# Expert weights cast in DRAM during the projections, expert rows gathered onto the bias instead of scattered, output loads by POOL's queue

**Profiler page.** The page is one execution under the profiler, slowest core; times in us unless marked ns, Lnnn a source line. Parts: engine busy times, 40 slices in busy tenths (PEclk is TensorE's granted clock), DMA queues, the critical chain, the costliest instruction groups (busy, mean ns, idle before and its releaser), DMA issues.

```text
span 1202.2 us, 20904 instructions; the slowest of 8 cores (1191.0 to 1202.2 us)
## 1 busy us (share of the span) xinstructions
PE 963.0 (80%) x5784; PEld 350.3 (29%) x5784; DVE 706.9 (59%) x1077; ACT 641.7 (53%) x791; POOL 480.3 (40%) x368
## 2 busy tenths in 40 slices
PE   1839999999969744566999899899899717998885
PEld 1314444444434311111233233233232202222222
DVE  2547989899844624345755344444344617678884
ACT  3344654644533123345665566576666817777680
POOL 2324655645689500000032232333232106556666
PEclk9969999999999855557899899899999959999998
DMA  9964562627636999999457677676676995553322
GB/s 190 219 190 108 174 191 82 201 71 193 159 73 121 149 214 222 239 211 227 139 104 168 137 147 166 136 166 150 146 173 141 154 329 208 180 162 141 141 97 79
DMA packets 90553, 195.23 MB, mean 162 GB/s; under 512 B 15096, under 2 KB 51064, under 8 KB 85072
## 3 DMA queue, kind: packets, MB, share of 16 engines
q1 hardware_dynamic: 73504, 137.22, 38.5%
q0 software_dynamic: 16656, 55.91, 27.6%
q10 hardware_dynamic: 288, 0.79, 0.2%
HBM read 152.73 MB, written 66.40 MB: 182 GB/s over the span
## 4 chain that ended last, share of the span: by engine, by line
PE 40%; DMA 28%; DVE 8%; issue 8%; SPq 6%; ACT 5%; POOL 3%; DVEq 0%; ACTq 0%; POOLq 0%
PE ps L815 9%; DMA ysum<-s_sb,s_sidx 9%; PE ps L927 8%; PE ps L944 6%; DMA ysum<-s_early,s_sidx 6%; PE ps L861 6%; PE ps L997 5%; DMA kvsp<-s_sb 5%; DMA ysum<-s_sb 4%; PE ps L960 4%; ACT s_sb L1182 3%; DVE s_sb L1510 2%; DMA s_sb<-kvsp 2%; DVE s_we L1310 2%; DMA ysum<-s_early 1%
## 5 line engine op out<-in xcount | busy, mean ns | idle before, releaser
L1182 ACT ACTIVATE s_sb<-ps 128x1024 bf16<-128x1024 f32 (+3 forms) x442 | 394.6, 932 | 212.3 <-PE ps L927 209.7
L927 PE MATMUL ps<-s_sb 64*128 64x512 bf16 (+3 forms) x1248 | 204.5, 384 | 118.8 <-DVE s_sb L1527 41.8
L944 PE MATMUL ps<-s_sb 128*64 128x512 bf16 (+3 forms) x1248 | 192.7, 393 | 5.6 <-DVE s_sb L1512 1.9
L815 PE MATMUL ps<-s_we 128*128 128x512 bf16 x768 | 177.4, 386 | 8.0 <-DVE s_sb L1356 6.4
L997 PE MATMUL ps<-s_we,s_sb 128*128 x624 | 173.9, 391 | 3.5 <-issue 1.2
L1512 DVE TENSOR_TENSOR s_sb<-s_sb 128x1024 bf16<-128x1024 bf16 (+3 forms) x198 | 140.6, 710 | 21.0 <-DVE s_sb L1507 0.5
L927 PEld LDWEIGHTS ps<-s_sb 64*128 64x128 bf16 x1248 | 52.3, 95 | 271.4 <-issue 267.7
L1510 DVE CAST s_sb<-ps 128x1024 bf16<-128x1024 f32 x70 | 85.4, 1221 | 77.9 <-PE ps L927 77.2
L861 PE MATMUL ps<-s_we 128*128 128x512 bf16 x512 | 124.2, 400 | 6.6 <-DVE s_we L1310 6.6
L1726 POOL TENSOR_TENSOR s_sb<-s_we 128x512 bf16<-128x512 f32 x64 | 80.3, 1276 | 77.4 <-DVE s_we L1310 77.0
L1310 DVE SCALAR_TENSOR_TENSOR s_we<-ps,s_bkT,s_we 128x512 f32<-128x512 f32 x128 | 87.5, 743 | 37.0 <-ACT s_sb L1153 27.2
(11 more groups left out here) (128 smaller groups left out, 1004.1 us busy)
## 6 DMA issues: line engine op xcount, KB each, us to landing
s_we<-x SPq DMA_DIRECT2D x48, 512.0 KB, 10.7
s_we<-we POOLq DMA_DIRECT2D x16, 1024.0 KB, 14.4
s_sb<-kvsp SPq DMA_DIRECT2D x8, 2048.0 KB, 10.1
s_sb<-kvsp SPq DMA_DIRECT2D x8, 1536.0 KB, 10.5
s_we<-rope SPq DMA_DIRECT2D x8, 1024.0 KB, 10.9
kvsp<-s_sb SPq DMA_DIRECT2D x32, 256.0 KB
kvsp<-s_sb SPq DMA_DIRECT2D x16, 512.0 KB, 4.9
s_sb<-kvsp SPq DMA_DIRECT2D x8, 1024.0 KB, 15.3
```

The costliest lines, as they stand in the source:

```text
L815: mm = E.matmul(ptri[n % 3][:, eo * 512:(eo + 1) * 512], w[c // 4][:, c % 4 * D + ki * 128: c % 4 * D + ki * 128 + 128], xnT[g % 2][:, ki ...
L927: mm = E.matmul(bank(slot[i][0] + u)[:, off:512], kv[n][64 * u:64 * u + 64, at:at + 128], qT[n % 4][64 * u:64 * u + 64, off:512], start=Tr ...
L944: mm = E.matmul(pz[64 * u:64 * u + 64, off:512], kv[n][:, at + u * 64:at + u * 64 + 64], pat[i % NPAT][:, u * 512 + off:(u + 1) * 512], st ...
L1182: E.activation(both_heads(pat[i % NPAT], off), pair(i, off), AF.Square).then_inc(s_act, 1)
```

**Starting point.**

| what | before |
|---|---|
| time, median of 3 | 1198.87 us (1197.73 to 1201.01) |
| profiled execution, time / span of its slowest core | 1203.78 / 1202.2 us |
| busy PE, DVE, ACT, POOL | 963.0, 706.9, 641.7, 480.3 us |
| software queue / main hardware queue | 55.91 MB, 27.6% of 16 engines / 137.22 MB, 38.5% |
| HBM read, written | 152.73, 66.40 MB |
| 600 to 700 us: PE busy, granted clock | 95.45 us, 0.97 |
| 700 to 820 us | 114.77 us, 0.97 |
| 820 to 900 us | 74.57 us, 0.98 |
| 900 to 1000 us | 64.61 us, 0.83 |
| idle before bias copies, 380 to 600 us, put down to bias stores | DVE 45.7 us; ACT 42.6 + 14.0 us |
| chain that ended last, at 966.97 us | 21.44 us, DMA s_sb<-kvsp |
| POOL in the last 300 us, one row block | 1.39 + 2.46 + 2.47 us, and 2.35 us for the sum |

**Reference program.**

```python
x = L0_attn_x                                   # (4, 4096, 1024) f32
xn = layernorm(x)
# attention: 16 heads of 64, no softmax
q = rope(rmsnorm(split(xn @ Wq.T + bq))); k = rope(rmsnorm(split(xn @ Wk.T + bk)))
v = split(xn @ Wv.T + bv)
pattern = square(einsum('bqhd,bkhd->bhqk', q, k) / 64) * causal
s = xn + einsum('bhqk,bkhd->bqhd', pattern, v).reshape(B, S, 1024) @ Wo.T
# mixture of 8 experts, the best 2 of each row
logits = xn @ gate_w.T + gate_b
g12 = softmax(top2(logits))                     # other experts weigh 0
f = sum over e of g12[e] * (xn @ expert_w[e] + expert_b[e])
out = x + s * silu(f)
```

**Modification.** The expert weights are cast from DRAM to DRAM (we to we_bf) by POOL's queue while the projections run, three blocks in a group of 512 rows from the second on; SyncE's queue loads them as bf16, four blocks at the end of the projections and twelve in groups 1 to 23. Expert tiles are planned from group 46 on. Each is stored as it is (yslots, in slot order). The bias tiles come last (groups 206 to 224 and between the output tiles) and stay in SBUF in y1; two gathers with add put the rows of the first and second expert onto them. POOL's queue issues these gathers and the first loads of x and z for the output. The layouts of wv, we and kvsp are cut so that one packet is 2 or 4 KB where it was up to 16 KB.

```diff
-B_FROM, B_TO = 1, 56
-CH_FROM, CH_TO = 66, 204
-O_FROM, O_TO = 226, 316
+CH_FROM, CH_TO = 46, 204
+B_FROM, B_TO = 206, 224
+O_FROM, O_TO = 222, 316
 ROWS_IN = 12
...
     wk_d = dt("wk", [C2, 128, D], F32, kind="ExternalInput")
-    wv_d = dt("wv", [2, 128, KI * 512], F32, kind="ExternalInput")
+    wv_d = dt("wv", [2, 4, 128, KI * 128], F32, kind="ExternalInput")
     wo_d = dt("wo", [C2, 128, D], F32, kind="ExternalInput")
-    we_d = dt("we", [2 * KI, 128, NE * 512], F32, kind="ExternalInput")
+    we_d = dt("we", [2 * KI, 4, 128, NE * 128], F32, kind="ExternalInput")
     gw_d = dt("gw", [KI, 128, NE], F32, kind="ExternalInput")
...
     qsp_d = dt("qsp", [C2, 128, SO], BF16)
-    kv_d = dt("kvsp", [C2, 128, NQG, 4, 512], BF16)
+    kv_d = dt("kvsp", [NQG, C2, 128, 4, 512], BF16)
     zsp_d = dt("zsp", [C2, 128, SO], BF16)
+    web_d = dt("we_bf", [2 * KI, 128, 4, NE * 128], BF16)
     xn_d = dt("xnrows", [SO + 128, D], BF16)
     slot_d = dt("slots", [NTILE * 128, 2], U32)
-    y_d = dt("ysum", [SO + 128, D], F32)
+    y_d = dt("yslots", [NTILE * 128, D], F32)
     out_d = dt("out", [SO, D], F32, kind="ExternalOutput")
...
-    chunks = [("B", rc, half) for rc in range(RCO) for half in range(2)]
-    NBIAS = len(chunks)
-    chunks.append(("T", 0, 0))
+    chunks = [("T", 0, 0)]
     for k in range(NTILE):
         chunks.append(("H", k, 0))
         if k + 1 < NTILE:
             chunks.append(("T", k + 1, 0))
         chunks.append(("H", k, 1))
     NLAST = len(chunks)
-    chunks += [("O", rc, half) for rc in range(ROWS_IN) for half in range(2)]
+    chunks += [("B", rc, half) for rc in range(ROWS_IN) for half in range(2)]
+    NBIAS = len(chunks)
+    for rc in range(ROWS_IN):
+        chunks += [("O", rc, 0), ("O", rc, 1)]
+        if rc >= 4 and rc + 8 < RCO:
+            chunks += [("B", rc + 8, 0), ("B", rc + 8, 1)]
     NCH = len(chunks)
+    biases = [ch[1:] for ch in chunks if ch[0] == "B"]
     chunk_no = {ch: c for c, ch in enumerate(chunks)}
...
+        def load_block(E, j):
+            E.wait_ge(s_web, 16 * 2 * KI)
+            E.dma_start(out=we[j][:, :],
+                        in_=web_d[j].rearrange("p s c -> p (s c)")
+                        ).then_inc(s_we, 16)
+
         def load_kv(E, n):
             qg, w = divmod(n, C2)
             if n >= 9:
                 E.wait_ge(s_av, end[kv_after(n)])
             E.dma_start(
-                out=kv[n][:, kv_base[n]:kv_base[n] + 2048 * (qg + 1)],
-                in_=kv_d[w, :, 0:qg + 1].rearrange("p g c r -> p (g c r)")
+                out=kv[n][:, kv_base[n]:kv_base[n] + 2048 * (qg + 1)]
+                .rearrange("p (g c) -> p g c", g=qg + 1),
+                in_=kv_d[0:qg + 1, w].rearrange("g p c r -> p g (c r)")
             ).then_inc(s_kv[n % C2], 16)
...
-        def bias_row(c):
-            rc, half = chunks[c][1:]
-            return yst[rc % 2][:, half * 512:(half + 1) * 512]
-
-        def store_bias(E, c):
-            rc, half = chunks[c][1:]
-            wait_chunk(E, c)
-            E.dma_start(out=y_d[rc * 128:(rc + 1) * 128,
-                                half * 512:(half + 1) * 512],
-                        in_=bias_row(c)).then_inc(s_yb[c % 4], 16)
-
-        def load_sum(E, rc):
-            if rc >= 12:
-                E.wait_ge(s_fin, rc - 11)
-            E.dma_start(out=y1[rc], in_=y_d[rc * 128:(rc + 1) * 128, :]
-                        ).then_inc(s_yg[rc // 4], 16)
+        def store_rows(E, k):
+            for half in range(2):
+                wait_chunk(E, chunk_no["H", k, half])
+            E.dma_start(out=y_d[k * 128:(k + 1) * 128, :], in_=yst[k % 2]
+                        ).then_inc(s_yo[k % 2], 16)
...
-        def wait_bias_free(E, c):
-            if c >= 4:
-                E.wait_ge(s_yb[c % 4], 16 * (c // 4))
-            elif c < 2:
+        def wait_row_free(E, k):
+            if k >= 2:
+                E.wait_ge(s_yo[k % 2], 16 * (k // 2))
+            elif k == 0:
                 E.wait_ge(s_vout[2], 16 * (RC // 2 // 3))
             else:
                 E.wait_ge(s_vm, 2 * RC)
-        def wait_row_free(E, k):
-            if k >= 2:
-                E.wait_ge(s_yo, 16 * (k - 1))
-            elif k == 0:
-                for i in range(4):
-                    E.wait_ge(s_yb[i], 16 * (NBIAS // 4))
+        def wait_sum_free(E, rc):
+            if rc >= 12:
+                E.wait_ge(s_fin, rc - 11)
+            else:
+                E.wait_ge(s_mh, 2 * NTILE)
+
+        def y1_half(rc, half):
+            return y1[rc][:, half * 512:(half + 1) * 512]
...
                         E.dma_start(
-                            out=kv_d[:, :, g % NGO, 2 + g // NGO,
+                            out=kv_d[g % NGO, :, :, 2 + g // NGO,
                                      j % 2 * 256:j % 2 * 256 + 256].rearrange(
...
                             load_q(E, n)
+                    if g == NG - 1 and q == 0:
+                        E.wait_ge(s_pj, 2 * last_q + 2)
+                        E.wait_ge(s_xn, RC)
+                        for j in (4, 8, 9, 10):
+                            load_block(E, j)
                     if g == NG - 1 and q == 1:
...
             load_kv(E, 8)
+            block_at = {1 + 2 * i: j for i, j in enumerate(
+                (11, 6, 12, 13, 14, 15, 0, 1, 2, 3, 7, 5))}
+            E.wait_ge(s_pj, 2 * NT)
+            E.wait_ge(s_rot, 4 * NKQ)
+            E.wait_ge(s_add, 2 * NKQ)
             for b in range(len(chunk_at)):
+                if b in block_at:
+                    E.wait_ge(s_sc, 2 * b)
+                    if block_at[b] == 5:
+                        E.wait_ge(s_av, end[1])
+                    load_block(E, block_at[b])
                 for n in range(9, NQ):
...
                 for c in sum(chunk_at[b - 1], []) if b >= 1 else []:
-                    if chunks[c][0] == "B":
-                        store_bias(E, c)
-
-                if b == first_y:
-                    E.wait_ge(s_mh, 2 * NTILE)
-                    E.wait_ge(s_yo, 16 * NTILE)
-                    for w in range(C2):
-                        load_z(E, w)
-                    for rc in range(4):
-                        load_xc(E, rc)
-                if first_y <= b < first_y + ROWS_IN:
-                    load_sum(E, b - first_y)
+                    if chunks[c][0] == "H" and chunks[c][2] == 1:
+                        store_rows(E, chunks[c][1])
                 for rc in out_at.get(b, []):
                     E.wait_ge(s_fin, rc + 1)
                     E.dma_start(out=out_d[rc * 128:(rc + 1) * 128, :],
                                 in_=yo[rc % 4]).then_inc(s_out[rc % 4], 16)
                     if rc + 4 < RCO:
                         load_xc(E, rc + 4)
-                    if rc + 12 < RCO:
-                        load_sum(E, rc + 12)
-
             for rc in range(ROWS_IN, RCO):
...
         def cast_block(E, j):
-            E.dma_start(out=we[j][:, :], in_=we_d[j]).then_inc(s_we, 16)
+            E.dma_start(out=web_d[j].rearrange("p s c -> s p c"),
+                        in_=we_d[j]).then_inc(s_web, 16)
...
-        def add_rows(E, c):
-
-            k = chunks[c][1]
-            wait_chunk(E, chunk_no["H", k, 0])
-            wait_chunk(E, c)
-            if k >= 1:
-                E.wait_ge(s_yo, 16 * k)
+        def gather_sum(E, rc, second):
+            s, i = ((s_g1, rc), (s_g2, RCO + rc))[second]
+            if second:
+                E.wait_ge(s_g1[rc % 4], 16 * (rc // 4 + 1))
             else:
-                for i in range(4):
-                    E.wait_ge(s_yb[i], 16 * (NBIAS // 4))
+                for half in range(2):
+                    wait_chunk(E, chunk_no["B", rc, half])
             E.indirect_dma_start(
-                out=y_d[:, :],
-                out_offset=bass.IndirectOffsetOnAxis(
-                    ap=sidx[:, 2 * k:2 * k + 1], axis=0),
-                in_=yst[k % 2], in_offset=None, compute_op=ALU.add
-            ).then_inc(s_yo, 16)
+                out=y1[rc], out_offset=None, in_=y_d[:, :],
+                in_offset=bass.IndirectOffsetOnAxis(
+                    ap=idx[:, i:i + 1], axis=0),
+                compute_op=ALU.add).then_inc(s[rc % 4], 16)
         def pool_rest(E, rc):
             t, x = xnr[rc % 2], xc[rc % 4]
-            E.wait_ge(s_xc[rc % 4], 16 * (rc // 4 + 1))
+            if rc < 4:
+                E.wait_ge(s_xc[rc], 16)
+            else:
+                E.wait_ge(s_xc[4 + rc % 4], 16 * (rc // 4))
             if rc >= 2:
...
-                if tiles[n] == (NGO, "K", 1):
-                    E.wait_ge(s_pj, 2 * last_q + 2)
-                    cast_block(E, 4)
-                if g == NG - 1 and (kind, q) in (("K", 1), ("K", 3),
+                if kind != "Q" and (kind, q) in (("K", 1), ("K", 3),
                                                  ("V", 1)):
-                    E.wait_ge(s_xn, RC)
-                    cast_block(E, {("K", 1): 8, ("K", 3): 9, ("V", 1): 10}
```

(100 more changed lines are left out.)

**After the run.** The edit cost 11.1% of the run time.

The changed kernel takes 1331.74 us (1326.93 to 1340.3, 4 runs) against 1199.94 us (1197.73 to 1201.75) of the kernel before beside it: a ratio of 1.1107, 95% interval 1.1035 to 1.1179. It is slower by 11%, where 1141 us was forecast. The profiled execution's slowest core has a span of 1325.6 us. Each ratio here is taken from executions in the chip's faster state alone, so it can differ a little from the quotient of the two medians.

What follows compares the result with a forecast made beforehand. Time was lost just behind the projections, with DMA engines 98% then 84% busy; TensorE set the pace from 600 to 900 us. Sum: 1199 - 45 - 15 + 10 + 5 - 13 = 1141 us, range 1105 to 1180.

Steps and rivals of the forecast that it cites:

- the casts would fit into the idle DMA time of the projections: Projections: about 95 us of f32 reads and casts fit into idle DMA time; slowed x loads and stores cost 10 us.
- the stage behind the projections would end 45 us sooner, and 15 more: Behind the projections: less DMA work wins some 45 us; higher clock, earlier experts and no bias-store wait add 15.
- the serial scatter-adds cost nothing: Expert stage: the serial scatter-adds lay beside a busy TensorE, so removing them gives nothing.
- POOL has just room for the gathers and loses 0 to 10 us: At the end: 32 gathers of about 1.6 us, 50 us, just fit POOL's 59 us idle; 0 to 10 us lost.
- the burst of loads holds TensorE less: At 967 us: the burst of loads that holds TensorE for 21 us gets smaller, 13 us won.
- The way to the other side: DRAM-to-DRAM casts far slower than into SBUF hold projections 60 us or more, POOL's gathers set the end: about 1215 us.

Runs made afterwards that it cites:

- a second kernel with the same projections: The changed kernel with the gathers onto the bias issued three rows earlier; 1248.39 us, ratio 1.0312 to the kernel before.

**Why the prediction was wrong.**

**The main cause.** The loss of 11% has two parts, and both are transfers that something in program order waits for. The larger is the short lead of the gathers that put the expert rows onto the bias, the smaller the casts of the expert weights from DRAM to DRAM beside the projections. With the gathers onto the bias issued three rows earlier and nothing else changed, the kernel's ratio to the kernel before falls from 1.111 to 1.031; with the expert weights cast straight into SBUF again, from 1.111 to 1.055; with both it is 0.986.

**That the casts would fit into the idle DMA time of the projections, at 10 us lost: wrong, this step failed first.** The engines' work was nearly sized: the software queue took 26.4% of 285 us for eleven of the sixteen blocks, 6.8 us per block or 109 us in all, against 95 forecast. But the idle share, taken for room, was not slack here. In the kernel before, from 150 to 345 us, the DMA engines were busy 46 and 58%, in bursts (1 to 352 GB/s in slices of 5 us), while TensorE was busy 93 to 95% and VectorE 81 to 89%. With the casts beside them the median x load of 60 to 345 us took 19.7 us in place of 11.3, a rope load 18.9 in place of 10.7, a store of normalised rows 10.7 in place of 4.5. From 60 to 490 us VectorE and ScalarE waited 85 us in total for such loads and stores, those of keys and values included, where only 10 us are seen in the kernel before. The projections ended 78 us later (mean over cores), and 37 us later with half of the casts. TensorE's granted clock fell from 1.00 to 0.74 between 260 and 345 us, where it was busy 67 of 85 us in place of 79, at 178 ns a matmul in place of 148; how much of the loss is the clock's was not tried.

POOL has a share too, whose size is open. It stood 25.6 us before it could issue one cast and 20.8 us before one slot store, and VectorE waited 18.2 and 27.4 us for POOL. With a cast in a few long packets instead of many short ones these stands were gone, but the median x load took 28.5 us in place of 19.7 and the projections ended as late: transfers alone, in such packets, are enough to delay them by 80 us. Why an x load takes longer beside the long packets was not shown.

**That the stage behind the projections would end 45 us sooner, and 15 more: right in kind.** First attention to first expert matmul went from 186 to 103 us. But a good part did not need the moved casts: with the casts back in this stage and the expert tiles 20 groups later it took 156 us, 30 less than before. The bias tiles and their stores are gone there, for which VectorE and ScalarE had waited 102 us; that this is the reason was not tried by itself. Moving the casts has to be judged with its price: with gathers early in both, the kernel with moved casts has the ratio 1.031, the other 0.986, so moving them costs about 4.5%, some 55 us.

**That the serial scatter-adds cost nothing: at most a small miss.** With the expert tiles in the same groups, the stretch of the expert tiles took 324 us with plain stores and 341 us before; TensorE was busy 316 and 322 us of it, so about 6 us are clock and 11 us idle time. Which part of that is the scatters' was not tried. All of the difference is 17 us, though the scatters make up 15% (178 us) of the chain that ended last in the kernel before: a share of that chain is no measure of what leaving the work out will win.

**That POOL has just room for the gathers and loses 0 to 10 us: wrong, and the larger miss.** POOL's room was sized well: 32 gathers took 52 us, and it stayed idle 123 us before its sums. The question should have been who waits: what was left out is the latency behind each gather (median 9.3 us from issue to landing) and what stands behind it: ScalarE runs the silu between attention's evictions, stood 110.5 us for gathers, and TensorE stood 88.8 us for its evictions. POOL issued the gather only after the row block ahead was finished, which needed TensorE. Last expert matmul to end of span took 267 us before, 382 after, and 296 with the gathers three rows earlier. In the 30 us that remain TensorE is busy 226 us in place of 201, with 15.9 us of bias matmuls and a granted clock of 0.84 in place of 0.91; they were not taken apart by a run.

**That the burst of loads holds TensorE less: right, and hidden.** The stand of the score matmuls for keys fell from 24.1 to 6.4 us, but at that point the first gathers now landed 29.5 and 16.0 us late on the chain that ended last.

**The way to the other side** named casts that hold the projections for 60 us or more and gathers that set the end, at 1215 us. Both came; the first for another reason (a cast took 6.8 us a block, hardly more than the 5.9 it was sized at), the second through ScalarE and much larger, so the time came out at 1332 us and not at 1215.

**What to carry to other kernels.**

An idle share of the DMA engines was not by itself room for background transfers: in the projections here, with 46 to 58% busy, sixteen casts cost 78 us. Look at the median from issue to landing of the loads in the foreground, at who waits for them, and at whether the issuing engine itself will have to stand. When one engine issues a transfer after its own work and another engine consumes it between tasks that feed the first, count the loop: issue, landing, consumer, and back. Here it was cured by issuing three rows earlier, at no cost in bytes: the ratio to the kernel before went from 1.111 to 1.031.

**What the runs showed of the hardware.**

- A cast from DRAM to DRAM in four pieces a row (4 KB read, 2 KB written) left 22181 packets for 11.06 MB on the software queue from 60 to 345 us, with the rows in one piece 2104 for 12.55 MB, and the queue's share of the DMA engines rose from 26.4 to 37.3%. With the many packets POOL stood 25.6 and 20.8 us in a single issue; with the few it never stood over 0.3 us before a slot store. The projections ended no earlier, as loads and stores became slower at the same time: the median x load took 28.5 us in place of 19.7, a store of keys and values of 512 KB 12.6 in place of 5.5.
- The delay of the projections went up about in step with the casts: 37 us for eight blocks, 78 us for sixteen (90 in a second kernel with the same projections), 2 us for none in DRAM.
- A gather with add of 128 rows of 4 KB took 1.6 us of POOL and landed after 6.3 to 31.5 us, median 9.3.
